# Four row tiles for the first MLP layer of an edge network, one bank for its scattered sums, and the window's turn moved behind a pick

## The chip, the cores and the metric

The kernel runs on one core of a Trainium2 chip. The metric is the device time of one execution in microseconds, as the median of several runs. TensorE (PE) multiplies, VectorE (DVE) and ScalarE (ACT) work on tiles, GpSimd (POOL) issues the gathers, and SyncE (SP) issues the plain loads.

## The reference

For each of 400,000 edges (sorted by destination) a small network turns 32 edge features into 256 weights. The weights mix the source node's 32 values with the edge's 4 direction values into a message. The messages are summed per destination node, a linear term is added, and every node's row is normalised.

```python
h = jax.nn.relu(edge_feat @ W1 + b1)              # 400000 x 64
w = (h @ W2 + b2).reshape(e, 4, MUL, MUL)         # 400000 x 256
s_e, v_e = s[src], v[src]                         # gather of 32 values an edge
m0 = ALPHA * (einsum('ei,eio->eo', s_e * sh0, w_000) + C110 * einsum('eim,em,eio->eo', v_e, sh1, w_110))
m1 = ALPHA * (einsum('ei,em,eio->eom', s_e, sh1, w_011) + einsum('eim,eio->eom', v_e * sh0, w_101))
out0, out1 = segment_sum(m0, dst), segment_sum(m1, dst)
x = layernorm(x + concat([out0 + s @ si_w0 / sqrt(8), out1 + v @ si_w1 / sqrt(8)]))
```

## The kernel before

The edges are cut into tiles of 128. A **batch** is 4 tiles, a **pair** is two batches that share one window of 96 destination nodes, and an iteration of the main loop holds 8 batches (u = 0 to 7), so 4 pairs. There are 782 batches, 391 pairs and 98 iterations. Every engine runs its own instruction stream in order; semaphores alone tie them, and nothing is reordered.

- **POOL** gathers the source rows, one indirect DMA for each tile (L411, `rows<-x_rows`). It may run up to 8 batches ahead (`prods_done` and `scaled` of batch g-8, and `src_in`). In an even batch it gathers all 4 tiles, in an odd one 3. That makes 7 gathers a pair, 2737 in all.
- The 8th tile of a pair is the **pick**: PE multiplies one-hot `masks` with the whole node table in SBUF (`pick`, L473). Half of it (low 0 to 3) stands in odd batches, the other half (low 4 to 7) in the next even batch. DVE then multiplies and sums `pick_ps` (L846, L855). DVE builds half of the masks (`find_keys` L832, `compare_keys` L838), ACT the other half (L615, L623).
- **PE** in a batch u: the second layer of batch u+1 (`edge_weights`, L438 and L444, into `w_ps`), for even u the first layer of the next pair (`hidden_pair`, L429, into `hid_ps`), for even u the turn of the previous pair's window (`turn_window`, L491), the pick's half (`pick_part`), and the scatter of batch u by one-hot columns (`scatter`, L457, into `win_ps`).
- **ACT**: the first layer's relu (L576), the scaled rows (L588), the distances and one-hots (L596 to L608).
- **DVE** in a batch: for even u `v_sh` over both batches (L775, it waits for the gathers of both), then the products with `w_ps` (L780, L792, L802), sums (L809) and the last product (L812). `sum_window` (L892) of the previous pair stands in the middle of an even batch, and `accumulate` (L907), which adds the turned window into `acc`, behind it.

The first layer writes the weights of all four tiles as 128-row blocks that are zero outside their own 32 rows. So each of its 4 matmuls streams all 128 rows of `feat_slot` through one 64-column half of the array. `win_ps` has two banks used in turn by pairs, each with the scattered sums in columns 0 to 359 and the turned window in columns 384 to 479.

Of the kernel before, what the change touches and what calls it, by code (L numbers as in the profile page):

```python
# [6 lines left out]
P = 128  # L7
# [5 lines left out]
ALU = mybir.AluOpType  # L13
# [39 lines left out]

TURN_COL = 384

# [37 lines left out]
def build(nc, x_rows, x_cols, x_table, src, pick_keys, pick_src, dst, dst_first, first_cols, dst_rows, feat,  # L93
# [18 lines left out]
    assert pick_keys.shape[1] == (PAIRS * n_iters + 1) * P  # L112
    assert highs * ROW <= 512 and highs == -(-n_nodes // KEYS) and n_nodes < 1 << 15
    table_cols = LOWS * ROW * highs

    with ExitStack() as ctx:
# [11 lines left out]
        self_w = sb("self_w", [P, ROW])  # L128
        w1_sb = sb("w1_sb", [P, TILES, 64])
        b1_sb = sb("b1_sb", [P, 1])  # L130
# [62 lines left out]

        hid_ps = psum("hid_ps", [P, 2, 2, P])
        w_ps = [psum(f"w_ps{s}", [P, TILES, W_ALL]) for s in range(2)]
        win_ps = psum("win_ps", [P, 2, 512])
        pick_ps = psum("pick_ps", [P, 512])
# [105 lines left out]
        fold_ps = [bank[:, 0:NODE_STEP] for bank in banks[0:2]]  # L303
        node_ps = [bank[0:NODE_P, :] for bank in (*banks[2:4], win_ps[:, 0, :], win_ps[:, 1, :])]

        @block.sync
        def _(sp):
# [16 lines left out]
            for to, what in ((cst[:, :], consts), (self_w[:, :], self_in_w),  # L324
                             (w1_sb[:, :, :].rearrange("p t k -> p (t k)"), w1),
                             (b1_sb[:, :], b1), (w2_sb[:, :], w2), (b2_sb[:, :], b2)):
                sp.dma_start(to, what).then_inc(consts_in, 16)
# [91 lines left out]
        def _(pe):  # L419
            def hidden_pair(i, u):  # L420

                i, u = i + u // UNROLL, u % UNROLL
                slot = u // LOAD
                pe.wait_ge(feat_in[slot], 16 * i + 16)
                at_least(pe, relu_done, UNROLL * i + u)
                at = (u % LOAD) * P
                for t in (0, 2, 1, 3):
                    half = t // 2 * HALF
                    mm = pe.matmul(hid_ps[half:half + HALF, :, t % 2, :], w1_sb[:, t, :],  # L429
                                   feat_slot[slot][:, at:at + 2 * P], start=True, stop=True)  # L430
                mm.then_inc(hid_ready, 2)
# [16 lines left out]
            def scatter(i, u, n, n_even):  # L448
                v = u // 2 % 2
                hot, terms, mark = onehot[v], prod[u % 2], u % 2 * ODD_AT  # L450
                pe.wait_ge(onehot_ready, UNROLL * i + u + 1)
                pe.wait_ge(msg_ready, UNROLL * i + u + 1)
                if u % 2 == 0:
                    at_least(pe, acc_done, UNROLL * i + u - 2)
                for t in range(n):
                    at = t * NEAR
                    mm = pe.matmul(win_ps[at:at + NEAR, v, 0:PRODS], hot[:, mark + at:mark + at + NEAR],  # L457
                                   terms[:, t, :, :, :].rearrange("e b i o -> e (b i o)"),
                                   start=u % 2 == 0, stop=u % 2 == 1 or t >= n_even)
# [26 lines left out]
            def turn_window(i, u, n=TILES):  # L486

                v = u // 2 % 2
                at, k = v * HALF, lanes(n)
                pe.wait_ge(win_summed, PAIRS * i + u // 2 + 1)  # L490
                pe.matmul(win_ps[at:at + SUMS, v, TURN_COL:TURN_COL + WINDOW], win_sum[v][0:k, :],  # L491
                          onehot[v][0:k, TURN_AT:ODD_AT], start=True, stop=True).then_inc(win_turned, 1)

            def scatter_slow(i, u, n):

                pe.wait_ge(edges_summed, UNROLL * i + u + 1)
                at_least(pe, acc_done, UNROLL * i + u)
                for t in range(n):
                    mm = pe.matmul(win_ps[0:SUMS, u % 2, t * P:(t + 1) * P], edge_sum[:, t, :], eye(P),
                                   start=True, stop=True)  # L500
                mm.then_inc(scattered, 1)

            def edges(slow):
                def step(i, first, last):
                    for u in range(batches(last)):
                        if not last or u + 1 < tail:
                            edge_weights(i, u + 1, tiles(u + 1, last))
                        if u % 2 == 0 and (not last or u + 2 < tail):
                            hidden_pair(i, u + 2)
                        if not slow and u % 2 == 0 and (not first or u > 0):  # L510
                            turn_window(i, u - 2)
                        pick_part(i, u, first, last)
                        if slow:
# [14 lines left out]
            pe.wait_ge(viol_ready, 1)  # L528
            pe.matmul(win_ps[0:1, 0, 0:P], span[:, CHECKS + 1:CHECKS + 2], eye(P), start=True, stop=True).then_inc(viol_row, 1)
            pe.wait_ge(flag_ready, 1)  # L530
# [34 lines left out]
        def _(act):  # L565
# [45 lines left out]
            def key_distances(k, s):  # L611

                act.wait_ge(keys_found, k)
                for low in range(SOME_LOWS):
                    op = act.activation(key_distance[:, low, :], key_row[s][:, :], ACT.Abs,  # L615
                                        bias=minus_key[:, low:low + 1])
# [72 lines left out]
        def _(dve):  # L689
# [50 lines left out]
            dve.wait_ge(viol_row, 1)  # L740
            dve.tensor_reduce(worst[:, 0:1], win_ps[0:1, 0, 0:P], AX_X, ALU.max).then_inc(checked, 1)
            dve.wait_ge(checked, 2 * CHECKS + 4)
# [144 lines left out]
            def sum_window(i, u, n):  # L887
# [4 lines left out]
                dve.tensor_reduce(win_sum[v][0:k, :].rearrange("n (b o) -> n b o", b=BLOCKS),  # L892
                                  win_ps[0:k, v, 0:PRODS].rearrange("n (b i o) -> n b o i", b=BLOCKS, i=TERMS), AX_X,
                                  ALU.add).then_inc(win_summed, 1)
# [5 lines left out]
            def accumulate(i, u, node):  # L900
# [5 lines left out]
                to = acc[at:at + SUMS, bass.ds(node, WINDOW)]  # L906
                dve.tensor_tensor(to, to, win_ps[at:at + SUMS, v, TURN_COL:TURN_COL + WINDOW],  # L907
                                  ALU.add).then_inc(acc_done, 2)
# [9 lines left out]
            def accumulate_slow(i, u, n):  # L918
# [5 lines left out]
                for t in range(n):  # L924
                    with dve.Fori(0, P) as e:
                        node = dve.value_load(dst_rows[:, bass.ds(g * BATCH + t * P + e, 1)],
                                              min_val=0, max_val=n_nodes - 1)
                        to = acc[0:SUMS, bass.ds(node, 1)]
                        dve.tensor_tensor(to, to, win_ps[0:SUMS, u % 2, bass.ds(e + t * P, 1)], ALU.add)
                        dve.drain()  # L930
                dve.sem_inc(acc_done, 1)

            def edges(slow):
                def step(i, first, last):
                    for u in range(batches(last)):
                        before = not first or u > 0
                        summed = before and not slow and u % 2 == 0

                        def between():
# [5 lines left out]

                        picks_before(i, u, first, last)
                        first_of = 1 if is_last_pair(u, last) else 2 if u % 2 == 0 else 0
                        node = messages(i, u, tiles(u, last), last, first_of, between)
                        if slow:
                            sum_edges(i, u, tiles(u, last))  # L950
                        if before and slow:
                            accumulate_slow(i, u - 1, tiles(u - 1, last))
                        elif summed:
                            accumulate(i, u - 2, node)
                        picks_after(i, u, first, last)
# [68 lines left out]
def layouts(x, src, dst, edge_attr_32, edge_attr_4, L0_gnn_W1, L0_gnn_b1, L0_gnn_W2, L0_gnn_b2,  # L1024
# [39 lines left out]

    w1 = np.zeros((TILES, 32, TILES, 64), x.dtype)
    for t in range(TILES):
        w1[t, :, t] = np.asarray(L0_gnn_W1)


    self_in_w = np.zeros((P, ROW), x.dtype)  # L1070
    for m in range(3):
# [14 lines left out]
        "sh": sh.reshape(batches * TILES, P, 4).transpose(1, 0, 2).reshape(P, -1),  # L1086
        "w1": w1.reshape(P, -1),
        "b1": np.tile(np.asarray(L0_gnn_b1), 2).reshape(P, 1),
# [24 lines left out]
```

## Time and profile before

| | |
|---|---|
| median of 3 runs | 3492.29 us (3492.22 to 3493.34) |
| the profiled execution's own time | 3489.1 us |
| its span in the trace | 3487.3 us |
| TensorE clock granted | 0.997 of full on average |
| main loop, about | from 45 to 3460 us of the span |

The span is what the trace covers; the rest of the profiled time lies around it. Each engine's busy time is the sum over its instructions, and idle time is put down to what released the engine. "issue" is a gap for which no semaphore is seen.

### The profile page before, as it was taken

Reading aid. Unit: us, or ns where it says so; the run is one execution under the profiler, and the core shown is the slowest. Engines: PE = TensorE matmul, PEld = TensorE weight load, DVE = VectorE, ACT = ScalarE, POOL = GpSimd, SP = SyncE. Lnnn points to the kernel's source line nnn. Section 1 sums busy time; section 2 is a strip of 40 time slices with the busy share of each in tenths; the row PEclk is TensorE's granted clock in tenths of the full one; section 3 lists DMA queues with packets and bytes.
Section 4 is the critical chain, followed back from the end, with each engine's and each line's share of the span. In section 5 each row is a group of like instructions: output and inputs, shape, how many; then the busy total and the mean of one; then the engine's idle time right before and its main releaser. Section 6 shows DMA issues by size and latency. Waiting matters only on the chain.

```text
span 3487.3 us, 94837 instructions
## 1 busy us (share of the span) xinstructions
PE 3327.8 (95%) x24279; PEld 2055.1 (59%) x24279; DVE 3111.4 (89%) x7095; ACT 2711.8 (78%) x9783; POOL 2595.4 (74%) x2741
## 2 busy tenths in 40 slices
PE   5999999999999999999999999999999999999998
PEld 3566566656566665656666656565666555666664
DVE  7889899989888888888888888898889998989897
ACT  5777777777777777777777777777777777777776
POOL 7777777777777777777777777777777777777773
PEclk9999999999999999999999999999999999999999
DMA  4111111111111111111111111111111111111111
GB/s 117 35 34 34 34 34 34 34 34 34 34 34 34 34 34 34 34 33 34 34 34 34 34 34 34 34 34 34 34 34 34 34 34 34 34 34 34 34 34 37
DMA packets 205847, 126.76 MB, mean 36 GB/s; under 512 B 107551, under 2 KB 180324, under 8 KB 205412
## 3 DMA queue, kind: packets, MB, share of 16 engines
q0 software_dynamic: 87584, 45.02, 9.2%
q1 hardware_dynamic: 118244, 81.52, 9.2%
q8 instruction: 7, 0.11, 0.0%
q14 instruction: 12, 0.10, 0.0%
HBM read 124.72 MB, written 1.60 MB: 36 GB/s over the span
## 4 chain that ended last, share of the span: by engine, by line
DVE 47%; issue 24%; PE 22%; DVEq 6%; DMA 0%; SPq 0%; ACT 0%; ACTq 0%
PE pick_ps L473 18%; DVE prod L792 12%; DVE prod L802 7%; DVE win_sum L892 6%; DVE prod_s L780 6%; PE win_ps L491 4%; DVE sum_s L809 4%; DVE inputs L787 3%; DVE v_sh L775 3%; DVE key_row L832 2%; DVEq L898 1%; DVEq L90 1%; DVE rows L855 1%; DVE picked_terms L846 1%; DVEq L846 1%
## 5 line engine op out<-in xcount | busy, mean ns | idle before, releaser
L411 POOL DMA_INDIRECT rows<-x_rows_dram,src_slot x2737 | 2595.2, 948 | 840.9 <-issue 800.1
L588 ACT ACTIVATE inputs<-rows,sh_slot 128x32 f32<-128x32 f32 x3125 | 743.5, 310 | 560.8 <-DVE rows L855 559.7
L473 PE MATMUL pick_ps<-x_high,masks 128*128 128x384 f32 (+1 forms) x3104 | 1144.9, 369 | 0.0
L473 PE MATMUL pick_ps<-x_low,masks 128*128 128x384 f32 (+1 forms) x3104 | 1056.5, 340 | 0.0
L444 PE MATMUL w_ps<-w_sb,hidden 64*128 64x256 f32 x6250 | 804.9, 377 | 0.3 <-ACT hidden L576 0.3
L792 DVE TENSOR_TENSOR prod<-w_ps,inputs 128x768 f32<-128x768 f32 (+1 forms) x782 | 740.1, 946 | 0.0
L596 ACT ACTIVATE dist<-cst,dst_sb 128x32 f32<-128x32 f32 x3125 | 738.6, 309 | 0.4 <-issue 0.4
L473 PEld LDWEIGHTS pick_ps<-x_high,masks 128*128 128x128 f32 x3104 | 581.7, 187 | 185.4 <-issue 128.9
L457 PE MATMUL win_ps<-prod,onehot 128*32 128x360 f32 x6250 | 636.1, 478 | 16.2 <-DVE prod L812 14.9
L444 PEld LDWEIGHTS w_ps<-w_sb,hidden 64*128 64x128 f32 x6250 | 603.4, 189 | 61.1 <-ACT hidden L576 0.8
L473 PEld LDWEIGHTS pick_ps<-x_low,masks 128*128 128x128 f32 x3104 | 584.9, 188 | 2.1
L802 DVE TENSOR_TENSOR prod<-w_ps,inputs 128x512 f32<-128x512 f32 (+1 forms) x782 | 530.6, 679 | 0.0
L615 ACT ACTIVATE key_distance<-key_row,minus_key 128x128 bf16<-128x128 int16 x1552 | 489.8, 386 | 7.1 <-DVE key_row L832 7.1
L846 DVE TENSOR_TENSOR picked_terms<-pick_ps,is_high 128x416 f32<-128x416 f32 x388 | 229.5, 591 | 273.2 <-PE pick_ps L473 273.2
L429 PE MATMUL hid_ps<-feat_slot,w_sb 128*64 128x256 f32 x3128 | 424.7, 392 | 27.7 <-DVE b_pieces L737 27.7
L576 ACT ACTIVATE hidden<-hid_ps,b_sb 128x512 f32<-128x512 f32 x391 | 268.9, 688 | 189.3 <-issue 120.0
L438 PEld LDWEIGHTS w_ps<-b_pieces,ones 64*128 64x128 bf16 x1563 | 74.7, 92 | 459.8 <-issue 459.8
L608 ACT ACTIVATE onehot<-dist,one_col 128x224 f32<-128x224 f32 (+1 forms) x782 | 334.6, 428 | 0.0
L780 DVE TENSOR_TENSOR prod_s<-w_ps,rows 128x256 f32<-128x256 f32 (+1 forms) x782 | 324.5, 415 | 0.3 <-PE w_ps L444 0.2
L809 DVE TENSOR_REDUCE sum_s<-prod_s 128x32 f32<-128x256 f32 (+1 forms) x782 | 318.1, 407 | 0.0
L429 PEld LDWEIGHTS hid_ps<-feat_slot,w_sb 128*64 128x64 f32 x3128 | 190.0, 136 | 213.6 <-issue 157.3
L438 PE MATMUL w_ps<-b_pieces,ones 64*128 64x512 bf16 x1563 | 305.0, 387 | 1.6 <-issue 1.6
(67 smaller groups left out, 2176.3 us busy)
## 6 DMA issues: line engine op xcount, KB each, us to landing
feat_slot<-feat_dram SPq DMA_DIRECT2D x196, 256.0 KB
rows<-x_rows_dram,src_slot POOLq DMA_INDIRECT x2737, 2.4
node_slot<-pick_keys_dram SPq DMA_DIRECT2D x195, 64.0 KB
sh_slot<-sh_dram SPq DMA_DIRECT2D x196, 32.0 KB
src_slot<-src_dram SPq DMA_DIRECT2D x196, 8.0 KB
y_sb<-x_table_dram SPq DMA_DIRECT2D x1, 1664.0 KB, 11.6
dst_sb<-dst_dram SPq DMA_DIRECT2D x1, 1568.0 KB, 6.4
first_sb<-dst_first_dram SPq DMA_DIRECT2D x1, 1568.0 KB, 10.5
```

The costliest lines, as they stand in the source:

```text
L411: pool.indirect_dma_start(out=rows[:, u, t, :], out_offset=None, in_=x_rows, in_offset=bass.IndirectOffsetOnAxis(ap=src_slot[u // LOAD][:, ...
L429: mm = pe.matmul(hid_ps[half:half + HALF, :, t % 2, :], w1_sb[:, t, :], feat_slot[slot][:, at:at + 2 * P], start=True, stop=True)
L444: mm = pe.matmul(w_ps[u % 2][:, t, :], hidden[u // 2 % 2][at:at + HALF, u % 2, t % 2, :], w2_sb[at:at + HALF, :], start=False, stop=t % 2 ...
L457: mm = pe.matmul(win_ps[at:at + NEAR, v, 0:PRODS], hot[:, mark + at:mark + at + NEAR], terms[:, t, :, :, :].rearrange("e b i o -> e (b i o)"),
L473: mm = pe.matmul(pick_ps[:, 0:some * ROW], masks[s][:, low, :], table[:, low, 0:some, :].rearrange("p h c -> p (h c)"), start=low == 0 and ...
L588: op = act.activation(inputs[:, u % 2, t, 0:ROW], rows[:, u, t, :], ACT.Copy, scale=sh_slot[u // LOAD][:, u % LOAD, t, 0:1])
L596: op = act.activation(dist[:, mark + t * NEAR:mark + (t + 1) * NEAR], cst[:, C_NEAR:C_NEAR + NEAR], ACT.Abs, bias=neg_local[:, bass.ds((UN ...
L615: op = act.activation(key_distance[:, low, :], key_row[s][:, :], ACT.Abs, bias=minus_key[:, low:low + 1])
L780: dve.tensor_tensor(prod_s[:, 0:n, :, :], w[:, :, W011:W_ALL].rearrange("p t (o i) -> p t o i", o=MUL), r[:, :, S_COL:ROW].unsqueeze(2).br ...
L792: dve.tensor_tensor(p[:, :, 0:3, 0:MUL, :], w[:, :, W101:W000].rearrange("p t (i o) -> p t i o", o=MUL).unsqueeze(2) .broadcast_to([P, n, ...
L802: dve.tensor_tensor(p[:, :, 3:BLOCKS, 0:MUL, :], w[:, :, W000:W011].rearrange("p t (b i o) -> p t b i o", b=2, o=MUL), y[:, :, S_COL:ROW + ...
L809: dve.tensor_reduce(sum_s[:, 0:n, :], prod_s[:, 0:n, :, :], AX_X, ALU.add).then_inc(sum_s_done, 1)
```

## The change

`w1` is now stored once for each group of 32 partitions, and each of the 4 first-layer matmuls uses only its own 32 rows of weights and features. Two tiles write bank 0 of `hid_ps`, two write bank 1, on different partition halves. `hid_ps` grows from one bank to two, so `win_ps` shrinks to one bank, shared by all pairs. The turned window moves into columns 416 to 511 of the picks' bank. To make that legal, the turn goes behind the pick's second half, it and the pick's first half wait for `acc_done`, and even scatters wait for `win_summed`. The relu reads two banks. Accumulate is written ahead of the odd batch instead of at the end of the even one. A wait of `key_distances` on its own engine's masks is added.

```diff
                 for t in (0, 2, 1, 3):
-                    half = t // 2 * HALF
-                    mm = pe.matmul(hid_ps[half:half + HALF, :, t % 2, :], w1_sb[:, t, :],
-                                   feat_slot[slot][:, at:at + 2 * P], start=True, stop=True)
+                    half, row = t // 2 * HALF, t * NEAR
+                    mm = pe.matmul(hid_ps[half:half + HALF, t % 2, 0:2 * P], w1_sb[row:row + NEAR, :],
+                                   feat_slot[slot][row:row + NEAR, at:at + 2 * P], start=True, stop=True)
...
                 if u % 2 == 0:
-                    at_least(pe, acc_done, UNROLL * i + u - 2)
+                    at_least(pe, win_summed, PAIRS * i + u // 2)
...
                 if lows[0] == 0:
                     at_least(pe, pick_multiplied, k - 1)
+                    at_least(pe, acc_done, 2 * (k - 1))
...
                 pe.wait_ge(win_summed, PAIRS * i + u // 2 + 1)
-                pe.matmul(win_ps[at:at + SUMS, v, TURN_COL:TURN_COL + WINDOW], win_sum[v][0:k, :],
+                at_least(pe, acc_done, UNROLL * i + u)
+                pe.matmul(pick_ps[at:at + SUMS, TURN_COL:TURN_COL + WINDOW], win_sum[v][0:k, :],
...
+                        pick_part(i, u, first, last)
                         if not slow and u % 2 == 0 and (not first or u > 0):
                             turn_window(i, u - 2)
-                        pick_part(i, u, first, last)
...
-                act.activation(hidden[u // 2 % 2][:, :, :, :], hid_ps[:, :, :, :], ACT.Relu,
+                act.activation(hidden[u // 2 % 2][:, :, :, :], hid_ps[:, :, 0:2 * P].rearrange("p h (u e) -> p u h e", u=2), ACT.Relu,
```

PE at the start of an even batch (u = 0 of the loop), before. `hid_ps` is the first layer, L491 the turn, L473 the pick's second half.

```order
L444 MATMUL w_ps<-w_sb,hidden 128x256 x3
L424 ISA
L429 MATMUL hid_ps<-feat_slot,w_sb 64x2x128 [waits relu_done,feat_in0]
L429 MATMUL hid_ps<-feat_slot,w_sb 64x2x128 x3
L490 REGISTER_ALU
L491 MATMUL win_ps<-onehot,win_sum 40x96 [waits win_summed]
L473 MATMUL pick_ps<-x_high,masks 128x384 [waits distant_masks_built]
```

The same place after the change (L475 is the pick, L494 the turn, L458 the scatter); the first piece is the start of the pick, the second its end.

```order
L445 MATMUL w_ps<-w_sb,hidden 128x256 x3
L425 ISA
L430 MATMUL hid_ps<-feat_slot,w_sb 64x256 [waits relu_done,feat_in0]
L430 MATMUL hid_ps<-feat_slot,w_sb 64x256 x3
L471 REGISTER_ALU
L475 MATMUL pick_ps<-x_high,masks 128x384 [waits distant_masks_built]
```

```order
L475 MATMUL pick_ps<-x_low,masks 128x384
L91 REGISTER_ALU [waits win_summed]
L494 MATMUL pick_ps<-onehot,win_sum 40x96 [waits acc_done]
L452 REGISTER_ALU
L458 MATMUL win_ps<-prod,onehot 32x360 [waits win_summed,msg_ready,onehot_ready]
```

The turn, with its wait for DVE's `win_sum`, now stands after the eight pick matmuls instead of before them. On DVE the order around the accumulate stays as it was; after the change, behind the last product of the even batch (u = 2), it reads:

```order
L816 TENSOR_TENSOR prod0<-sum_s,sh_slot0 128x4x3x8 [waits sum_s_done]
L909 REGISTER_ALU [waits acc_done]
L911 ISA [waits win_turned]
L911 TENSOR_TENSOR acc<-acc,pick_ps 40x96
L850 ISA [waits selected,picked]
L850 TENSOR_TENSOR picked_terms<-pick_ps,is_high 128x416
```

The accumulate reads `pick_ps` instead of `win_ps`, and nothing moved. POOL's and SP's streams are not touched.

## Rows read from the trace of the kernel before

**Rows 1.** The page: busy time by engine.

```profile
PE 3327.8 (95%) x24279; PEld 2055.1 (59%) x24279; DVE 3111.4 (89%) x7095; ACT 2711.8 (78%) x9783; POOL 2595.4 (74%) x2741
```

**Rows 2.** Waits: engine, line, waited for; us, times, longest.

```profile
POOL rows L411 <- issue: 800.1, 2626, 0.3
...
DVE picked_terms L846 <- PE pick_ps L473: 273.2, 388, 1.2
...
PE win_ps L491 <- DVE win_sum L892: 102.6, 385, 0.6
```

**Rows 3.** Timeline of PE, one pair: start, length in us, count.

```profile
1718.01 1.03 PE L444 MATMUL w_ps<-w_sb,hidden 64*128 64x256 f32 x8
1718.97 1.08 PE L429 MATMUL hid_ps<-feat_slot,w_sb 128*64 128x256 f32 x8
1720.28 0.36 PE L491 MATMUL win_ps<-onehot,win_sum 128*40 128x96 f32 x2 [0.23 <-DVE win_sum L892]
1720.57 0.44 PE L473 MATMUL pick_ps<-x_high,masks 128*128 128x384 f32 x1
...
1722.16 0.80 PE L457 MATMUL win_ps<-prod,onehot 128*32 128x360 f32 x6
```

**Rows 4.** Timeline of DVE, the same pair.

```profile
1713.66 0.59 DVE L846 TENSOR_TENSOR picked_terms<-pick_ps,is_high 128x416 f32<-128x416 f32 x1 [0.65 <-PE pick_ps L473]
...
1717.35 0.69 DVE L838 TENSOR_TENSOR masks<-key_row,key_const 128x512 fp32r<-128x512 int16 x1
1717.96 0.35 DVE L775 TENSOR_TENSOR v_sh<-rows,sh_slot 128x192 f32<-128x192 f32 x1
...
1719.71 0.52 DVE L892 TENSOR_REDUCE win_sum<-win_ps 128x40 f32<-128x360 f32 x1
...
1721.37 0.25 DVE L907 TENSOR_TENSOR acc<-acc,win_ps 40x96 f32 x1
1722.38 0.59 DVE L846 TENSOR_TENSOR picked_terms<-pick_ps,is_high 128x416 f32<-128x416 f32 x1 [0.76 <-PE pick_ps L473]
...
1726.02 0.69 DVE L838 TENSOR_TENSOR masks<-key_row,key_const 128x512 fp32r<-128x512 int16 x1
```

**Rows 5.** POOL's gathers by their line: ns min/median/max, first and last start; landing.

```profile
L411 POOL DMA_INDIRECT rows<-x_rows_dram,src_slot x2737: 940/945/1688, 3.4 to 3435.6; - x196
...
DMA to landing us min/median/max: 2.2/2.4/12.2
```

**Rows 6.** Stretch from 1000 to 2000 us, gathers alone: length, busy (count), clock, DMA.

```profile
1000.00:2000.00 1000.00, 756.26 (x801) 1.00 0.18 34
```

**Rows 7.** Timeline of POOL: the first gather of batch 8.

```profile
48.79 0.94 POOL L411 DMA_INDIRECT rows<-x_rows_dram,src_slot  x1 [3.96 <-DVE prod L802]
```

**Rows 8.** The line of `v_sh` (L775): length, first and last start.

```profile
L775 DVE TENSOR_TENSOR v_sh<-rows,sh_slot x392: 209/351/419, 45.4 to 3459.7; 128x192 f32<-128x192 f32 x195, 128x72 f32<-128x72 f32 x1
```

**Rows 9.** Timeline: DVE instructions and the gathers that start under them.

```profile
106.10 0.69 DVE L838 TENSOR_TENSOR masks<-key_row,key_const 128x512 fp32r<-128x512 int16 x1
106.16 1.45 POOL L411 DMA_INDIRECT rows<-x_rows_dram,src_slot  x1 [0.30 <-issue]
...
123.90 0.69 DVE L838 TENSOR_TENSOR masks<-key_row,key_const 128x512 fp32r<-128x512 int16 x1
124.16 1.25 POOL L411 DMA_INDIRECT rows<-x_rows_dram,src_slot  x1 [0.30 <-issue]
...
141.91 0.35 DVE L775 TENSOR_TENSOR v_sh<-rows,sh_slot 128x192 f32<-128x192 f32 x1
141.94 1.14 POOL L411 DMA_INDIRECT rows<-x_rows_dram,src_slot  x1 [0.30 <-issue]
...
1714.50 0.95 DVE L792 TENSOR_TENSOR prod<-w_ps,inputs 128x768 f32<-128x768 f32 x1
1714.59 0.95 POOL L411 DMA_INDIRECT rows<-x_rows_dram,src_slot  x1 [0.30 <-issue]
...
1717.09 0.95 POOL L411 DMA_INDIRECT rows<-x_rows_dram,src_slot  x1 [0.30 <-issue]
```

More of the change, by code:

```diff
@@ L50 @@
 PRODS = SUMS * TERMS
-TURN_COL = 384
+TURN_COL = 416
 X_VEC, X_SCAL = SUMS, HALF + SUMS
@@ L112, in build @@
     assert pick_keys.shape[1] == (PAIRS * n_iters + 1) * P
-    assert highs * ROW <= 512 and highs == -(-n_nodes // KEYS) and n_nodes < 1 << 15
+    assert highs * ROW <= TURN_COL <= 512 - WINDOW and highs == -(-n_nodes // KEYS) and n_nodes < 1 << 15
     table_cols = LOWS * ROW * highs
@@ L128, in build @@
         self_w = sb("self_w", [P, ROW])
-        w1_sb = sb("w1_sb", [P, TILES, 64])
+        w1_sb = sb("w1_sb", [P, 64])
         b1_sb = sb("b1_sb", [P, 1])
@@ L192, in build @@
         x_rest = y_sb[:, :, :, :].rearrange("p k q c -> p (k q c)")[:, 0:table_cols]
-        hid_ps = psum("hid_ps", [P, 2, 2, P])
+        hid_ps = psum("hid_ps", [P, 2, 512])
         w_ps = [psum(f"w_ps{s}", [P, TILES, W_ALL]) for s in range(2)]
-        win_ps = psum("win_ps", [P, 2, 512])
+        win_ps = psum("win_ps", [P, 512])
         pick_ps = psum("pick_ps", [P, 512])
@@ L303, in build @@
         fold_ps = [bank[:, 0:NODE_STEP] for bank in banks[0:2]]
-        node_ps = [bank[0:NODE_P, :] for bank in (*banks[2:4], win_ps[:, 0, :], win_ps[:, 1, :])]
+        node_ps = [bank[0:NODE_P, :] for bank in (*banks[2:4], win_ps[:, :], pick_ps[:, :])]
         @block.sync
@@ L453, in scatter @@
                 if u % 2 == 0:
-                    at_least(pe, acc_done, UNROLL * i + u - 2)
+                    at_least(pe, win_summed, PAIRS * i + u // 2)
                 for t in range(n):
                     at = t * NEAR
-                    mm = pe.matmul(win_ps[at:at + NEAR, v, 0:PRODS], hot[:, mark + at:mark + at + NEAR],
+                    mm = pe.matmul(win_ps[at:at + NEAR, 0:PRODS], hot[:, mark + at:mark + at + NEAR],
                                    terms[:, t, :, :, :].rearrange("e b i o -> e (b i o)"),
@@ L498, in scatter_slow @@
                 for t in range(n):
-                    mm = pe.matmul(win_ps[0:SUMS, u % 2, t * P:(t + 1) * P], edge_sum[:, t, :], eye(P),
+                    mm = pe.matmul(win_ps[0:SUMS, t * P:(t + 1) * P], edge_sum[:, t, :], eye(P),
                                    start=True, stop=True)
@@ L528, in _ @@
             pe.wait_ge(viol_ready, 1)
-            pe.matmul(win_ps[0:1, 0, 0:P], span[:, CHECKS + 1:CHECKS + 2], eye(P), start=True, stop=True).then_inc(viol_row, 1)
+            pe.matmul(win_ps[0:1, 0:P], span[:, CHECKS + 1:CHECKS + 2], eye(P), start=True, stop=True).then_inc(viol_row, 1)
             pe.wait_ge(flag_ready, 1)
@@ L613, in key_distances @@
                 act.wait_ge(keys_found, k)
+                at_least(act, distant_masks_built, k - 1)
                 for low in range(SOME_LOWS):
@@ L740, in _ @@
             dve.wait_ge(viol_row, 1)
-            dve.tensor_reduce(worst[:, 0:1], win_ps[0:1, 0, 0:P], AX_X, ALU.max).then_inc(checked, 1)
+            dve.tensor_reduce(worst[:, 0:1], win_ps[0:1, 0:P], AX_X, ALU.max).then_inc(checked, 1)
             dve.wait_ge(checked, 2 * CHECKS + 4)
@@ L928, in accumulate_slow @@
                         to = acc[0:SUMS, bass.ds(node, 1)]
[L929 removed]
+                        dve.tensor_tensor(to, to, win_ps[0:SUMS, bass.ds(e + t * P, 1)], ALU.add)
                         dve.drain()
@@ L937, in step @@
                         summed = before and not slow and u % 2 == 0
+                        if before and not slow and u % 2 == 1 and (not first or u > 1):
+                            accumulate(i, u - 3, node)
+                        picks_before(i, u, first, last)
+                        first_of = 1 if is_last_pair(u, last) else 2 if u % 2 == 0 else 0
                         def between():
@@ L944, in between @@
                             return node
-                        picks_before(i, u, first, last)
-                        first_of = 1 if is_last_pair(u, last) else 2 if u % 2 == 0 else 0
-                        node = messages(i, u, tiles(u, last), last, first_of, between)
+                        read = messages(i, u, tiles(u, last), last, first_of, between)
+                        if summed:
+                            node = read
                         if slow:
@@ L952, in step @@
                             accumulate_slow(i, u - 1, tiles(u - 1, last))
-                        elif summed:
-                            accumulate(i, u - 2, node)
                         picks_after(i, u, first, last)
@@ L1062, in layouts @@
     b2 = np.pad(np.tile(weight_columns(np.asarray(L0_gnn_b2)), (PIECES, 1)), ((0, HALF - PIECES), (0, 0)))
-    w1 = np.zeros((TILES, 32, TILES, 64), x.dtype)
-    for t in range(TILES):
-        w1[t, :, t] = np.asarray(L0_gnn_W1)
     self_in_w = np.zeros((P, ROW), x.dtype)
@@ L1086, in layouts @@
         "sh": sh.reshape(batches * TILES, P, 4).transpose(1, 0, 2).reshape(P, -1),
-        "w1": w1.reshape(P, -1),
+        "w1": np.tile(np.asarray(L0_gnn_W1), (TILES, 1)),
         "b1": np.tile(np.asarray(L0_gnn_b1), 2).reshape(P, 1),
```

6 lines of the change are left out of this document (3 added, 3 removed).

## The prediction

> **What bounds the kernel now.** I read the page's busy times first, then the waits, then one pair of the main loop on PE, DVE and POOL in order of time, and last the gathers alone.
>
> PE is busy 95% of the span and DVE 89%, POOL only 74% [rows 1]. PE's one real wait is for the window's sum, ahead of the turn: 102.6 us. DVE's one real wait is for the pick's end, 273.2 us in 388 pairs, 0.70 us a pair [rows 2]. The timeline shows them as one ring. DVE's window sum ends at 1720.23, the turn starts at 1720.28, the pick's second half at 1720.57, and DVE, done with its accumulate at 1721.62, waits to 1722.38 for that pick [rows 3, 4]. From one multiply (L846, 1713.66) to the next is 8.72 us: 6.57 us of DVE up to the window sum's end and 2.15 us of turn and pick.
>
> POOL's 74% misleads. Behind each of 2626 gathers stands a gap of 0.3 us that nothing releases [rows 2], so a gather of 0.945 us [rows 5] holds POOL for 1.25 us. 801 gathers start in 1000 us [rows 6], one each 1.248 us. Seven make 8.74 us, and the loop's pair takes (3459.7 - 45.4) / 390 = 8.755 us [rows 8]. POOL is never idle, from its first gather to the last at 3435.6 us. So two things limit the loop at almost one rate: the ring of DVE and PE, and POOL's count of gathers. Gathers are consumed late only because POOL got ahead at the start: the last starts 24 us before the last `v_sh` [rows 5, 8] but needs only 2.4 us to land.
>
> **The change on the consumers' side.** First layer: eight matmul instructions in 1.08 us [rows 3]. They come in pairs, so four slots, and a slot of the second layer's eight (1.03 us, the same width) is about 0.22 us. With four row and column tiles at once I take two slots less, 0.43 us a pair off PE. Bounds: 0 (nothing overlaps) and 0.65 (three slots). The turn moves behind the pick. The pick then starts when the first layer ends, not at 1720.57, and the turn's wait for the window sum is filled by 1.6 us of pick. One more change of array shape stands between pick, turn and scatter. Such a change costs 0.1 us now (the second layer's four slots from 1718.01 are over at 1718.87, the first layer starts at 1718.97), so I take +0.1 (bounds 0 and 0.3). PE's own work a pair is now 8.72 less its wait of about 0.3, so 8.4; after it 8.4 - 0.43 + 0.1 = 8.1 us.
>
> DVE's own work is 8.72 less the wait of 0.65 to 0.76 [rows 4], so about 8.0 us. The accumulate now needs turn and pick: with PE kept waiting at the scatter for DVE's last product, PE comes round to the end of the turn some 8.1 us later, half a microsecond ahead of DVE's need if the pair takes 8.7. The new wait for `acc_done` ahead of the pick's first half costs nothing, since the multiply that this pick awaits already stands behind the accumulate on DVE. The even scatter's wait for `win_summed` is passed before its `msg_ready`. The relu's two banks and the ACT wait are hidden: ACT has 22% idle. If only this side counted, the pair would go from 8.755 to about 8.15 us, and 390 pairs would give 235 us: 3257 us.
>
> **What POOL allows.** The change takes no gather away. From batch 8's first gather at 48.79 us [rows 7], 30 gathers are done and 2707 are left: 48.79 + 2706 x 1.2486 = 3427.5 us for the start of the last, with 2 us for early delays 3429. It lands 2.4 us later, `v_sh` follows 0.1 to 0.2 us behind, and from the last `v_sh` to the end it is 3487.3 - 3459.7 = 27.6 us [rows 8]. So the span cannot fall below about 3460 us. The faster consumers eat the lead of about 20 us in some 30 pairs and then wait for each pair's last gather.
>
> **What then happens to POOL's rate.** The rows of the loop's first turns show what stretches a gather [rows 9]. The masks' compare starts at 106.10 and ends at 106.79; the gather that starts at 106.16 takes 1.45 us, 0.51 more. At 123.90 and 141.91 the same: the gather is held until the DVE instruction has ended, and its excess is that end less the gather's start less 0.125 us (106.79 - 106.155 - 0.125 = 0.51; 0.31 and 0.19 for the others). The product at 1714.50, which reads PSUM, stretches nothing. What stretches reads two operands from SBUF: masks (L838, 0.69 us) and `v_sh` (L775, 0.35). Only a DVE instruction that starts before the gather does so: in the loop the masks start at 1717.35, 0.26 us behind the gather at 1717.09 [rows 4, 9], and end before the next, and that gather takes 0.95 us. The two rates are so close that each holds the other in that phase.
>
> [...]
>
> Once the consumers wait for data, their phase against the gathers is set by the landing. Put the start of a pair's last gather at 0. It lands at 2.35, `v_sh` starts at about 2.5 (one wake-up 0.05 us, as from window sum to turn, and one or two more waits in the stream). From `v_sh` to the next masks is 3.41 (1717.96 to 1721.37) + 0.25 (accumulate) + 3.64 (1722.38 to 1726.02) = 7.3 us without the pick's wait [rows 4]. So the masks run from 9.8 to 10.5. The gather that starts at 8 x 1.2486 = 9.99 lies under them and is held for 10.54 - 9.99 - 0.125 = 0.43 us. A gather held e moves the next pair's gathers back by e, so its masks collide less; `v_sh` (2.5 to 2.85) then meets the gather of 2.50 + e and holds it for 0.225 - e. Steady: e + 0.225 - e + e = 0.43, so e = 0.2, and both together cost 0.22 us a pair. Bounds: 0, if the masks start 0.1 to 0.4 us later (behind the gather's start), and 0.30. I take 0.22: 8.74 + 0.22 = 8.96 us a pair. Over 360 pairs 79 us, and 4 us for the first 30, in which phases sweep through: 3460 + 83 = 3543 us of span. The median of the runs is 3492.3 against a span of 3487.3, so +5 is carried: 3548 us.
>
> **Rivals.**
> 1. *POOL binds, and the phase is clean.* For: the masks miss the clean side by only 0.15 us in 10, and accumulate or ACT may delay DVE by that much. Against: the sum above, and landings that scatter from 2.2 us up. 3460 + 5 = 3465 us, faster by 0.8%.
> 2. *Half of both*: pairs whose `v_sh` waits longer for its semaphores are clean, the others not. About 0.05 to 0.12 us a pair, 3482 to 3508 us.
> 3. *Nothing overlaps in the first layer*, so the change doesn't do what it says. For: the two tiles of a bank have different rows. PE then needs 8.5 us, still under POOL's 8.74, and the turn comes just when DVE wants it, some tenths later at worst, which is the clean side: 3465 to 3490 us. The Trainium skill (TensorEngine Tiling (Array Packing), section "Gotcha 1: PSUM Pressure") says that different row tiles can't use one bank at the same time. No row here shows it, and by it this rival would hold: about 3475 us.
> 4. *POOL doesn't bind*: its 0.3 us gap shrinks when it is waited for. Against: the first gathers, with nothing to wait for, have the same pitch. 3257 us at the extreme.
>
> **Numbers.** Forecast as worked out (pair of 8.9 to 9.05 us) 0.52, rival 1 0.27, rival 2 0.10, rival 3 0.08, rival 4 0.03. The forecast's own range is 3518 to 3580 us. To leave out no more than 2 in 10 the range takes in the clean case: 3460 to 3580 us. A difference of 0.2% (7 us) is about what can be told from no change. Slower by more: the forecast and half of rival 2, 0.57. Within: 0.06. Faster: 0.37.
>
> **What would show it.** Right: first-layer group 0.6 us long instead of 1.08; `v_sh` waits 0.5 to 1 us a pair; multiply waits for PE no more; the mean gather is above 0.945 by 0.03 us, with many of 1.1 to 1.4 us, each under masks or `v_sh`; 2737 gathers still fill the span. Wrong: if the gathers stay at 0.945 us, the phase was clean (rival 1); if fewer than 801 gathers start in 1000 us without longer ones, POOL waits for something else; if more start, rival 4.

## The result

The changed kernel takes 3538.95 us (median of 4 runs, 3536.06 to 3541.87); the kernel before, on the same chip, 3492.26 us (3491.04 to 3493.34). The ratio is 1.0134, 95% interval 1.0116 to 1.0151: slower. 3548 us was forecast, with a range of 3460 to 3580.

The page of the changed kernel, busy time by engine, and the first line of the chain that ended last:

```profile
PE 3193.4 (90%) x24279; PEld 1969.6 (56%) x24279; DVE 3141.1 (89%) x7095; ACT 2713.1 (77%) x9783; POOL 2663.6 (75%) x2741
...
POOL 30%; PE 19%; issue 17%; DVE 15%; DMA 15%; DVEq 1%; POOLq 1%; ACT 1%; SPq 0%; ACTq 0%
```

PE's busy time fell by 134 us [rows 1] and the kernel became slower. The one engine with much more busy time and as many instructions is POOL, by 68 us. Its gathers by their line (ns min/median/max, first and last start), and the stretch from 1000 to 2000 us:

```profile
L412 POOL DMA_INDIRECT rows<-x_rows_dram,src_slot x2737: 938/944/1694, 3.5 to 3503.4; - x196
```

```profile
1000.00:2000.00 1000.00, 761.40 (x784) 0.99 0.17 34
```

The median gather is as short as before, and yet 784 start in 1000 us instead of 801 [rows 6], so a minority must be long (the mean is 973 ns, 948 before). The last gather starts 67.8 us later than in [rows 5]. Behind it only 33.2 us are left to the end, against 51.7 before, because the lead of the gathers over the last `v_sh` is eaten up: 67.8 - 18.5 = 49.3 us, the whole difference of the two spans. The waits of the changed kernel (us, times, longest) and the line of `v_sh`:

```profile
ACT inputs L591 <- DMA rows<-x_rows_dram,src_slot: 690.4, 685, 1.9
...
DVE v_sh L779 <- DMA rows<-x_rows_dram,src_slot: 268.1, 291, 2.2
...
DVE acc L911 <- PE pick_ps L494: 39.3, 63, 2.0
```

```profile
L779 DVE TENSOR_TENSOR v_sh<-rows,sh_slot x392: 208/358/429, 45.0 to 3508.9; 128x192 f32<-128x192 f32 x195, 128x72 f32<-128x72 f32 x1
```

DVE's wait for the pick [rows 2] is gone, and almost the same time (268 against 273 us) now stands ahead of `v_sh`, on the gathers' landing. The pair takes (3508.9 - 45.0) / 390 = 8.88 us, 8.755 before [rows 8]. One pair of the loop, PE, DVE and POOL (start, length):

```profile
1732.46 0.36 PE L494 MATMUL pick_ps<-onehot,win_sum 128*40 128x96 f32 x2
...
1733.30 0.25 DVE L911 TENSOR_TENSOR acc<-acc,pick_ps 40x96 f32 x1
...
1733.51 0.59 DVE L850 TENSOR_TENSOR picked_terms<-pick_ps,is_high 128x416 f32<-128x416 f32 x1
...
1737.14 0.69 DVE L842 TENSOR_TENSOR masks<-key_row,key_const 128x512 fp32r<-128x512 int16 x1
1737.28 1.38 POOL L412 DMA_INDIRECT rows<-x_rows_dram,src_slot  x1 [0.30 <-issue]
...
1738.99 0.66 PE L430 MATMUL hid_ps<-feat_slot,w_sb 32*64 32x256 f32 x8
...
1739.14 0.36 DVE L779 TENSOR_TENSOR v_sh<-rows,sh_slot 128x192 f32<-128x192 f32 x1 [1.30 <-DMA rows<-x_rows_dram,src_slot]
```

Three things are to be seen. The first layer takes 0.66 us instead of 1.08 [rows 3]. Ends of matmuls are modelled, but their starts say the same: counted over 300 pairs, the first four of the eight start within 0.02 us and the pick 0.59 us behind the first, where in swap_only below, with the first layer of before, it starts 1.01 us behind. The accumulate and the multiply follow each other with no wait. And the gather of 1737.28 starts under the masks and takes 1.38 us: 0.44 more, which is the masks' end (1737.83) less the gather's start less 0.125. Counted over the whole trace, 203 of the 389 masks hold a gather that starts under them, with a mean excess of 0.352 us, `v_sh` 44 times (0.087) and the last product (`prod<-sum_s,sh_slot`, two operands in SBUF as well) 25 times (0.038). Together that is 76 us, close to POOL's 68 us of added busy time (before, 3 masks and 34 `v_sh`).

### The profile page after: what moved, and what is told of

It reads as the page before. It is cut to its first block, busy times and chain, and to the rows that moved or that the text cites. A ratio compares the mean times of both kernels' runs of the same rounds, so it can differ in the third digit from the quotient of the medians.

```text
span 3536.6 us, 95905 instructions
## 1 busy us (share of the span) xinstructions
PE 3193.4 (90%) x24279; PEld 1969.6 (56%) x24279; DVE 3141.1 (89%) x7095; ACT 2713.1 (77%) x9783; POOL 2663.6 (75%) x2741
## 4 chain that ended last, share of the span: by engine, by line
POOL 30%; PE 19%; issue 17%; DVE 15%; DMA 15%; DVEq 1%; POOLq 1%; ACT 1%; SPq 0%; ACTq 0%
POOL rows L412 30%; DMA rows<-x_rows_dram,src_slot 13%; PE pick_ps L475 7%; PE w_ps L445 4%; PE win_ps L458 4%; DVE prod L806 4%; DVE prod L796 4%; DVE win_sum L896 2%; DVE prod_s L784 2%; PE w_ps L439 2%; PE hid_ps L430 1%; DMA src_slot<-src_dram 1%; DVE sum_s L813 1%; DVE inputs L791 1%; ACT inputs L591 1%
## 5 line engine op out<-in xcount | busy, mean ns | idle before, releaser
L412 POOL DMA_INDIRECT rows<-x_rows_dram,src_slot x2737 | 2663.4, 973 | 840.5 <-issue 717.7
L475 PE MATMUL pick_ps<-x_high,masks 128*128 128x384 f32 (+1 forms) x3104 | 1148.1, 370 | 0.0
L475 PE MATMUL pick_ps<-x_low,masks 128*128 128x384 f32 (+1 forms) x3104 | 1059.8, 341 | 0.0
L458 PE MATMUL win_ps<-prod,onehot 128*32 128x360 f32 x6250 | 638.2, 478 | 249.7 <-issue 172.2
L445 PE MATMUL w_ps<-w_sb,hidden 64*128 64x256 f32 x6250 | 818.5, 382 | 0.3 <-ACT hidden L579 0.3
L475 PEld LDWEIGHTS pick_ps<-x_high,masks 128*128 128x128 f32 x3104 | 585.8, 189 | 285.4 <-issue 282.7
L445 PEld LDWEIGHTS w_ps<-w_sb,hidden 64*128 64x128 f32 x6250 | 611.3, 192 | 64.0 <-ACT hidden L579 0.8
L475 PEld LDWEIGHTS pick_ps<-x_low,masks 128*128 128x128 f32 x3104 | 587.7, 189 | 2.1
L779 DVE TENSOR_TENSOR v_sh<-rows,sh_slot 128x192 f32<-128x192 f32 x392 | 141.3, 360 | 272.1 <-DMA rows<-x_rows_dram,src_slot 268.1
L458 PEld LDWEIGHTS win_ps<-prod,onehot 128*32 128x32 f32 x6250 | 134.3, 107 | 417.4 <-issue 415.1
L579 ACT ACTIVATE hidden<-hid_ps,b_sb 128x512 f32<-128x512 f32 x391 | 261.7, 669 | 43.7 <-PE hid_ps L430 26.1
L430 PE MATMUL hid_ps<-feat_slot,w_sb 32*64 32x256 f32 x3128 | 259.3, 401 | 28.1 <-DVE b_pieces L741 28.1
```

Of the source, the lines that this page charges most:

```text
L412: pool.indirect_dma_start(out=rows[:, u, t, :], out_offset=None, in_=x_rows, in_offset=bass.IndirectOffsetOnAxis(ap=src_slot[u // LOAD][:, ...
L445: mm = pe.matmul(w_ps[u % 2][:, t, :], hidden[u // 2 % 2][at:at + HALF, u % 2, t % 2, :], w2_sb[at:at + HALF, :], start=False, stop=t % 2 ...
L458: mm = pe.matmul(win_ps[at:at + NEAR, 0:PRODS], hot[:, mark + at:mark + at + NEAR], terms[:, t, :, :, :].rearrange("e b i o -> e (b i o)") ...
```

## Experiments

All are compared with the kernel before, run beside them (3491 to 3495 us). In the cuts of code, "..." marks what is left out. First, what binds each kernel.

**few_before, few_after.** The same edit in the kernel before and in the changed one. It leaves out the third tile of every odd batch in iterations 1 to 96, so the output is not the reference's:

```diff
...
         def by_dma(i, u, last):
-            return tiles(u, last) - is_picked(i, u, last)
+            left_out = u % 2 == 1 and not isinstance(i, int)
+            return tiles(u, last) - is_picked(i, u, last) - left_out
```

> The kernel before with one gather fewer a pair in iterations 1 to 96 (6 instead of 7; the third tile of every odd batch there keeps old rows, so that part of the output is not the reference's). My theory: before the change the ring of DVE and PE and POOL's gathers run at almost one rate, so taking POOL away (6 x 1.2486 = 7.49 us a pair) shows the ring alone: a pair of 8.66 to 8.72 us, 45 + 390 x 8.69 + 28 + 2 = 3464 us, range 3445 to 3485, and DVE's wait for the pick stays at 0.6 to 0.8 us a pair. Rival (POOL's gathers are the whole bound of before, the consumers are far faster): near 3300 us.

> The changed kernel with one gather fewer a pair in iterations 1 to 96 (the third tile of every odd batch there keeps old rows). My theory: POOL binds the changed kernel, and the consumers alone take 8.05 to 8.2 us a pair (the shortest distance of two v_sh in its trace is 8.053 us): 45 + 390 x 8.12 + 28 + 2 = 3242 us, range 3215 to 3290. The gathers that start under the masks are still stretched, which then costs nothing. Rival (the new order of turn and pick, or the shared banks, are what made the kernel slow): it stays above 3450 us, because these are not touched.

Measured: few_before 3495.88 us, ratio 1.0004 (0.9995 to 1.0014). few_after 3289.03 us, 0.9411 (0.9395 to 0.9427). In few_before the page's groups (instructions, busy time, mean ns, idle time before) show the gathers' busy time down to 2248 us, and in the waits the one for the pick is the old one:

```profile
L415 POOL DMA_INDIRECT rows<-x_rows_dram,src_slot x2353 | 2248.4, 956 | 1192.3 <-issue 722.9
```

```profile
DVE picked_terms L850 <- PE pick_ps L477: 273.8, 388, 1.2
```

The gathers' idle time rises and the kernel's time stays, so before the change the ring of DVE and PE binds, alone. In few_after the chain is

```profile
PE 96%; issue 2%; DVE 1%; DMA 0%; SPq 0%; DVEq 0%; ACT 0%; ACTq 0%
```

The change made the consumers 0.5 us a pair faster (few_after's `v_sh` starts from 44.6 to 3259.5 us, 8.24 us a pair), and POOL takes it all back, and more. The new order and the shared bank are not what costs. few_before missed my time by 32 us and lies outside my range: I had taken 8.69 us for the ring, the short pairs of the trace, and it is 8.77 ((3464.7 - 44.8) / 390). few_after took 47 us more than my 3242, at the upper end of my range.

**swap_only.** The kernel before with PE's order alone changed:

```diff
+                        pick_part(i, u, first, last)
                         if not slow and u % 2 == 0 and (not first or u > 0):
                             turn_window(i, u - 2)
-                        pick_part(i, u, first, last)
```

> The kernel before with only PE's order changed: the turn stands behind the pick's second half, still in the window's own bank. My theory: the pick starts at 1720.05 instead of 1720.57 and is over 0.5 us earlier, but the turn now ends after it and DVE's accumulate, which stands ahead of the multiply, needs the turn: multiply at about 1722.4 as now. So within 0.6% of before, 3475 to 3505 us, and the wait moves from the multiply to the accumulate. Rival (the order itself costs what the change lost): 3530 us or more.

**wide_w1.** The changed kernel with the first layer of before:

```diff
...
-                    mm = pe.matmul(hid_ps[half:half + HALF, t % 2, 0:2 * P], w1_sb[row:row + NEAR, :],
-                                   feat_slot[slot][row:row + NEAR, at:at + 2 * P], start=True, stop=True)
+                    mm = pe.matmul(hid_ps[half:half + HALF, t % 2, 0:2 * P], w1_sb[:, t, :],
+                                   feat_slot[slot][:, at:at + 2 * P], start=True, stop=True)
...
```

> The changed kernel with the first layer as before: each matmul over all 128 rows with the zero-padded weights, but still in two banks, one bank for the sums, turn behind the pick. My theory: the row tiles alone are what made PE and DVE faster than POOL and let the masks slide over the gathers; without them first layer takes 1.08 us again, the turn and the accumulate come 0.43 us later, the ring is back at 8.65 to 8.75 us, and the time is 3475 to 3510 us, below the changed kernel's 3539. Rival (the shared banks and the added waits made it slow): 3539 us or more, since the PE work is longer too.

Measured: swap_only 3515.27 us, 1.0058 (1.0042 to 1.0075). wide_w1 3525.22 us, 1.0090 (1.0073 to 1.0107). Both miss what I expected, and on the same side. swap_only's masks and a gather, its wait for the landing, and its gathers:

```profile
1752.60 0.69 DVE L838 TENSOR_TENSOR masks<-key_row,key_const 128x512 fp32r<-128x512 int16 x1
1752.65 1.46 POOL L411 DMA_INDIRECT rows<-x_rows_dram,src_slot  x1 [0.30 <-issue]
```

```profile
DVE v_sh L775 <- DMA rows<-x_rows_dram,src_slot: 186.6, 248, 2.2
```

```profile
L411 POOL DMA_INDIRECT rows<-x_rows_dram,src_slot x2737 | 2638.8, 964 | 841.6 <-issue 734.3
```

The order alone frees the consumers enough for POOL to bind, and 117 masks then hold a gather. I had read positions off the trace of before, where PE stands still for the window's sum. Going round the ring instead, with PE's own work (8.4 us a pair, by the prediction) and no stop at the turn, gives less than POOL's 8.74. That is reasoned, but swap_scalar below bears it out: the same order with longer masks, and 8.72 us a pair ((3447.1 - 45.4) / 390). So the change needed no row tiles to end up behind POOL; they only bring more pairs there. wide_w1 (137 masks) lies between swap_only and the changed kernel, and its 0.42 us more of PE work a pair makes it 14 us faster than the changed kernel.

Next, the masks. If they hold the gathers, their kind, length and place must set the time.

**scalar_masks.** Four compares, each with one number a partition, instead of one compare of two SBUF tensors:

```diff
...
-                dve.tensor_tensor(masks[s][:, 0:SOME_LOWS, :],
-                                  key_row[s][:, :].unsqueeze(1).broadcast_to([P, SOME_LOWS, P]),
-                                  key_const[:, :, :], ALU.is_equal).then_inc(keys_compared, 1)
+                for low in range(SOME_LOWS):
+                    op = dve.tensor_scalar(masks[s][:, low, :], key_row[s][:, :],
+                                           minus_key[:, SOME_LOWS + low:SOME_LOWS + low + 1], None, ALU.is_equal)
+                op.then_inc(keys_compared, 1)
...
```

> The changed kernel, its DVE masks built by four compares of 128 columns, each of key_row with one number a partition, instead of one compare with two SBUF tensors. DVE's work a pair is the same or about 0.15 us longer. My theory: the compare with two SBUF operands is what holds the gathers that start under it (203 of them in the changed kernel's trace, 0.35 us each), so with one operand no gather is held by the masks, the mean gather goes from 973 to under 950 ns, a pair takes 8.75 to 8.77 us, and the span is 3464 to 3475 us, the time 3466 to 3478. Rival (the gathers are slowed by something else, or any DVE access to SBUF does it): 3535 us or more, gathers still 970 ns.

**delay** (one more sum, its result unused, ahead of `key_row`) and **moved** (the compare behind the next `v_sh`), each against the changed kernel:

```diff
...
+                    dve.tensor_reduce(idle_sum[:, :], cst[:, 0:270], AX_X, ALU.add)
                     find_keys(node_slot[w // 2][:, w % 2, :], k, w % 2)
```

```diff
                                       ALU.mult).then_inc(v_sh1_done, first_of)
+                    if u % 2 == 0 and (u > 0 and not last or u == 0 and not (isinstance(i, int) and i == 0)):
+                        compare_keys(PAIRS * i + u // 2 + 1, (u // 2 + 1) % 2)
...
                     find_keys(node_slot[w // 2][:, w % 2, :], k, w % 2)
-                    compare_keys(k, w % 2)
```

> The changed kernel with one more DVE instruction a pair, a sum over 270 columns of a constant (0.34 us, its result unused), ahead of key_row and masks. My theory: work is added on an engine that has room (8.05 us of 8.74), and only the phase shifts: the masks start 0.34 us later, in most pairs behind the start of the gather that they held. Landings scatter, so some pairs still collide, now with the next gather: pair 8.80 to 8.83 us, time 3485 to 3500 us, less than the changed kernel's 3539 though it does more. Rival (DVE's length is what costs): 3539 + 0.34 x 390 = 3670 us at most, anything above 3545.

> The changed kernel with the DVE masks moved from behind key_row to right behind the next v_sh; same instructions. My theory: v_sh follows the last gather's landing, 2.5 us behind its start in half of the pairs and 2.8 to 3.4 us in the others, so the masks run from 2.85 to 3.5 us (free) or up to 4.1 (on the gather at 3.75): less holding than now, pair 8.80 to 8.84 us, 3485 to 3505 us. Rival (the place makes no difference): 3539 us.

**swap_scalar.** swap_only with the edit of scalar_masks.

> The kernel before with the turn behind the pick (as in swap_only, 3515 us) and the masks by four compares with one number a partition; first layer over 128 rows, banks as before. My theory: once the ring is under POOL's 8.743 us and the masks hold no gather, POOL's count of gathers is all that is left: 8.745 to 8.78 us a pair, 3462 to 3480 us, the same as scalar_masks within 8 us, so that the row tiles are worth nothing here. Rival (the first layer's length still binds): 3490 us or more, 10 us or more above scalar_masks.

Measured: scalar_masks 3473.08 us, 0.9946 (0.9929 to 0.9962). delay 3486.50, 0.9987 (0.9978 to 0.9997). moved 3478.23, 0.9963 (0.9948 to 0.9977). swap_scalar 3475.51, 0.9952 (0.9936 to 0.9969). So it is neither the length of DVE's work nor the new order or banks that costs: three edits that leave the count of gathers alone take 52 to 66 us off the changed kernel's time, and one takes 40 off swap_only's; delay and scalar_masks do it while they make DVE's work longer. In scalar_masks a gather that starts just behind `v_sh`'s start is held, and one that starts inside the four compares keeps its length:

```profile
1735.95 0.36 DVE L779 TENSOR_TENSOR v_sh<-rows,sh_slot 128x192 f32<-128x192 f32 x1
1736.00 1.13 POOL L412 DMA_INDIRECT rows<-x_rows_dram,src_slot  x1 [0.30 <-issue]
...
1743.44 0.90 DVE L843 TENSOR_SCALAR masks<-key_row,minus_key 128x128 fp32r<-128x128 int16 x4
1743.69 0.94 POOL L412 DMA_INDIRECT rows<-x_rows_dram,src_slot  x1 [0.30 <-issue]
```

In moved the masks follow `v_sh` at a fixed distance and so fit between two gathers; only 16 hold one. That is fewer than I had expected, and 3478 us lies below my range of 3485 to 3505:

```profile
1753.97 0.95 POOL L412 DMA_INDIRECT rows<-x_rows_dram,src_slot  x1 [0.30 <-issue]
1753.97 0.39 DVE L779 TENSOR_TENSOR v_sh<-rows,sh_slot 128x192 f32<-128x192 f32 x1 [0.60 <-DMA rows<-x_rows_dram,src_slot]
1754.29 0.68 DVE L844 TENSOR_TENSOR masks<-key_row,key_const 128x512 fp32r<-128x512 int16 x1
1755.22 0.94 POOL L412 DMA_INDIRECT rows<-x_rows_dram,src_slot  x1 [0.30 <-issue]
```

**split_masks.** Four compares, but still with two SBUF tensors each, to part the kind of operand from the length:

```diff
-                dve.tensor_tensor(masks[s][:, 0:SOME_LOWS, :],
-                                  key_row[s][:, :].unsqueeze(1).broadcast_to([P, SOME_LOWS, P]),
-                                  key_const[:, :, :], ALU.is_equal).then_inc(keys_compared, 1)
+                for low in range(SOME_LOWS):
+                    op = dve.tensor_tensor(masks[s][:, low, :], key_row[s][:, :], key_const[:, low, :], ALU.is_equal)
+                op.then_inc(keys_compared, 1)
```

> The changed kernel, its masks by four compares of 128 columns that each still read two SBUF tensors (key_row and its part of key_const). It parts the kind of operand from the length of the instruction. If back-to-back compares with two SBUF operands hold a gather to the last one's end, gathers stay at 970 ns and the time at 3520 to 3560 us. If the hold ends with the single short compare (0.2 us, so at most 0.1 us of excess), the mean gather is under 955 ns and the time 3470 to 3490 us; then scalar_masks (3473 us) gained by its short instructions as much as by its operand. My theory fixes only that a gather is held to the end of the instruction that it starts under, and so leans to the second: 3480 us.

Measured: 3493.04 us, 1.0005 (0.9996 to 1.0014), mean gather 956 ns. I had leaned to 3480 us, with 3490 as the upper bound, so this misses by a little; it is far from the 3520 to 3560 us of the other case. A gather is held only to the end of the one short compare that it starts under (151 times, 0.087 us):

```profile
533.40 0.90 DVE L843 TENSOR_TENSOR masks<-key_row,key_const 128x128 fp32r<-128x128 int16 x4
533.65 1.06 POOL L412 DMA_INDIRECT rows<-x_rows_dram,src_slot  x1 [0.30 <-issue]
```

So of scalar_masks' 66 us, 46 come from the short instructions and 20 from comparing with a number instead of a second tensor. That the length alone isn't it, long instructions show: in the changed kernel's trace 683 gathers start under the product of 0.95 us (one operand in PSUM) with more than 0.125 us of it left, and 58 under the picks' sum of 0.58 us (one operand), and none is longer.

**before_scalar.** The edit of scalar_masks in the kernel before.

> The kernel before with the same four compares as scalar_masks and nothing else. There the ring of DVE and PE binds, and its masks hold almost no gather (3 in the whole trace). My theory: the edit that took 66 us off the changed kernel costs here what it adds to DVE, 0.88 us instead of 0.69 for the masks: 0.19 x 390 = 74 us, 3565 us, range 3550 to 3585. Rival (fewer held gathers help everywhere): 3490 us or less.

Measured: 3552.39 us, 1.0177 (1.0162 to 1.0193). The edit that takes 66 us off the changed kernel adds 61 where the ring binds. My 3565 us was 13 too high, inside my range.

**best.** scalar_masks with `prod_s` ahead of `v_sh` in even batches.

> The changed kernel with the four one-operand compares of scalar_masks, and with prod_s (reads PSUM, holds no gather) ahead of v_sh in even batches. In scalar_masks v_sh, which follows the landing by a fixed time, still starts just before a gather 60 times and holds each by 0.13 us. My theory: v_sh 0.34 us later starts behind that gather; pair 8.745 to 8.755 us, 3463 to 3470 us, below scalar_masks (3473), and near the 3460 us that 2737 gathers need. Rival (v_sh later collides with the next gather when the landing is late, or the reduce behind it waits): 3473 us or more.

Measured: 3473.76 us, 0.9954 (0.9940 to 0.9967): no better than scalar_masks. My 3463 to 3470 us is missed. `v_sh` holds 6 gathers now instead of 58, as expected, and the last gather of the profiled execution starts 5 us earlier. But scalar_masks' profiled execution is the longest of its four (spans of 3476.1, 3470.9, 3471.6 and 3470.1 us), so these 5 us are no gain that the runs show. Its gathers:

```profile
L412 POOL DMA_INDIRECT rows<-x_rows_dram,src_slot x2737: 941/947/1685, 3.4 to 3437.3; - x196
```

Read from the page's groups and the gathers' lines, one relation holds over all kernels with 2737 gathers in which POOL binds:

| kernel | gathers' busy time | last gather starts | difference | span |
|---|---|---|---|---|
| changed | 2663.4 | 3503.4 | 840.0 | 3536.6 |
| wide_w1 | 2650.0 | 3489.6 | 839.6 | 3523.5 |
| swap_only | 2638.8 | 3479.9 | 841.1 | 3514.3 |
| split_masks | 2616.9 | 3456.2 | 839.3 | 3490.6 |
| delay | 2608.9 | 3448.2 | 839.3 | 3481.9 |
| scalar_masks | 2602.0 | 3442.1 | 840.1 | 3476.1 |
| moved | 2601.3 | 3441.3 | 840.0 | 3475.4 |
| swap_scalar | 2599.9 | 3441.5 | 841.6 | 3475.6 |
| best | 2597.2 | 3437.3 | 840.1 | 3471.5 |

The last gather starts 840 us (the gaps of 0.3 us and the start) plus the gathers' busy time into the span, and 33 to 35 us later the kernel ends. The span less the gathers' busy time is 873 to 876 us in all nine, so within 3 us each microsecond that DVE holds POOL is a microsecond of span. That leaves nothing for the granted clock, which was 0.990 in the changed kernel's profiled run and 0.993 to 0.998 in the eight others. In the kernel before the difference is 840.4 too, since POOL never waits there behind the first 70 us, but the kernel ends 51.7 us behind the last gather: the ring decides that. In before_scalar the ring is slow enough to keep POOL waiting as well, and the difference is 3496.1 - 2618.3 = 877.8.

## Why the prediction came out right, and what of it did not

- **Two limits at almost one rate.** Right in size. few_before adds which of the two binds: without a seventh of the gathers the time is the same, so it was the ring.
- **First layer 0.43 us shorter.** 0.42 measured. Two tiles that share a bank, on different partition halves, do overlap: eight instructions in 0.66 us, four of them started within 0.02 us. The Trainium skill (TensorEngine Tiling (Array Packing), section "Gotcha 1: PSUM Pressure") has it that different row tiles cannot use one bank at the same time. By that rule nothing would have been saved; this trace differs where the tiles write different partition halves, and the measurement decides.
- **Consumers at 8.15 us a pair.** few_after shows 8.24 with PE on 96% of the chain. The step that was mis-sized is PE's own work, 8.1 us in the sum; which of its terms was too small, no run parts.
- **POOL binds at 8.74 us, and the lead is eaten.** Right. The last `v_sh` starts 5.5 us behind the last gather, 24.1 before; `v_sh` waits 0.7 us a pair.
- **The hold by the masks, 0.22 us a pair, 83 us in all.** Right in kind, 15 us too much in size: POOL's busy time grew by 68 us. I had reasoned to a steady state of 0.2 us in every pair. In fact 203 pairs are held by 0.35 us and the others by almost nothing, so that the mean of 0.17 us a pair comes near my 0.22 is in part luck. A likely reason, which no run isolates: the last gather of the odd batches 1 and 5 of an iteration lands 2.30 to 3.29 us behind its start (5 to 95 of 100, counted over the trace), that of 3 and 7 in 2.25 to 2.42, so that `v_sh` and all behind it are thrown about. In moved the same batches land in 2.2 to 2.4 us, so the late landings too come with the phase. Against these 15 us, the last gather's start without any hold was 6 us later than I counted (840 us plus 2595 of busy time is 3435, I had 3429) and the end behind it 3 us longer: 3536.6 us of span for 3543. The median lies 2.4 us above that span, where I carried 5. Together that is the 9 us between 3548 and 3539: errors of both signs that partly cancel.
- **That the accumulate never waits.** Wrong, cheaply: 63 waits of 39 us in all, which POOL's limit covers.
- **Rival 3**, that without an overlap in the first layer the phase would be clean and the time 3465 to 3490 us. wide_w1 has that longer first layer and takes 3525 us. This step failed: I let the turn come "just when DVE wants it", which nothing in the profile fixes. A PE with 8.5 us of work in a pair of 8.74 isn't pinned to anything.
- **Rival 1**, the clean phase at 3465 us, did not come by itself, but moved reaches 3478 us by moving the masks off the gathers, and scalar_masks, swap_scalar and best 3473 to 3476 us by compares that hardly hold them. The kernel changed here is worth its gain only with one of these edits: scalar_masks is 0.54% faster than before. swap_scalar does as well without row tiles and with the old banks, so at POOL's limit these are worth nothing.

## What to carry to other kernels

When two resources run at almost one rate, relieving one is worth only the small distance to the other, and it changes who waits for whom: a phase that was locked by chance to a harmless place begins to slide. So ask of a faster stage what will pace it next, and what the paced instructions will lie upon. For gathers issued by GpSimd beside DVE, look for DVE instructions with two SBUF operands; make them short, give them one operand, or tie them to an event that puts them between two gathers.

## What the runs showed of the hardware

A gather can hold a DVE instruction too, but not the same ones. When `key_row` (one SBUF operand, int16, 0.18 us) starts 0.55 us behind a gather's start, it takes 0.43 us and ends 0.98 us behind it (25 times in the changed kernel; started 0.05 to 0.5 us behind, it keeps its 0.18):

```profile
557.07 0.95 POOL L412 DMA_INDIRECT rows<-x_rows_dram,src_slot  x1 [0.30 <-ACT inputs L591]
557.62 0.43 DVE L836 TENSOR_SCALAR key_row<-node_slot 128x128 int16<-128x128 int16 x1
```

The one-operand compares of scalar_masks, which do not hold gathers as a rule (mean excess 0.013 us in 227 cases), are stretched in the same way: 159 start 0.52 to 0.66 us behind a gather's start and take 0.33 to 0.47 us instead of 0.28. The two-tensor compares, which do hold gathers, are not: 156 of split_masks start in that stretch and take 0.27 to 0.30 us, and the long ones keep their 0.69 us, here in the kernel before:

```profile
140.69 0.94 POOL L411 DMA_INDIRECT rows<-x_rows_dram,src_slot  x1 [0.30 <-issue]
...
141.30 0.69 DVE L838 TENSOR_TENSOR masks<-key_row,key_const 128x512 fp32r<-128x512 int16 x1
```

The Trainium skill (SBUF — State Buffer, section "SBUF: two separate sides") describes an exclusive lock that goes to whichever of a DVE or a GpSimd instruction starts first, for the whole instruction; it names a DVE instruction with two SBUF inputs against a GpSimd instruction that reads SBUF. These rows agree in one direction: the two-tensor compare holds the gather, which reads `src_slot` in SBUF, to its own end (0.44 us at 1737.28). They differ in the other, and the measurement decides: a gather that started first does not delay the two-tensor compare, and delays the one-operand ones only in part of its length (0.24 us at 557.62). Which part of a gather's work is held, and what it does in that stretch, no run here isolates.
